# A head with batch 1 projected in the shared expert's banks, and other bank pairs and load order at its end

**Profiler page.** The page is one execution under the profiler, slowest core; times in us unless marked ns, Lnnn a source line. Parts: engine busy times, 40 slices in busy tenths (PEclk is TensorE's granted clock), DMA queues, the critical chain, the costliest instruction groups (busy, mean ns, idle before and its releaser), DMA issues.

```text
span 428.4 us, 8668 instructions
## 1 busy us (share of the span) xinstructions
PE 358.5 (84%) x2768; PEld 266.1 (62%) x2768; DVE 242.9 (57%) x649; ACT 202.9 (47%) x367; POOL 146.1 (34%) x168
## 2 busy tenths in 40 slices
PE   1545184898999999899877889999999999999981
PEld 1333163687878888788766756666665666666651
DVE  4745662796978897978585543333333333333330
ACT  3715441785868686767233523433333343434340
POOL 3410405273544537241430003342422433333332
PEclk9856579799999999999999999999999999999998
DMA  7980211263543625570714543534544445434300
GB/s 221 373 227 15 49 38 53 49 191 91 143 147 79 221 63 209 64 236 7 240 54 137 150 99 49 75 52 61 62 56 62 62 60 62 65 45 69 41 7 0
DMA packets 60251, 42.65 MB, mean 100 GB/s; under 512 B 46000, under 2 KB 57520, under 8 KB 58800
## 3 DMA queue, kind: packets, MB, share of 16 engines
q1 hardware_dynamic: 50880, 31.47, 28.3%
q0 software_dynamic: 9328, 10.63, 15.0%
HBM read 19.10 MB, written 12.75 MB: 74 GB/s over the span
## 4 chain that ended last, share of the span: by engine, by line
PE 50%; DVE 14%; issue 14%; POOL 10%; DMA 5%; ACT 3%; SPq 3%; POOLq 1%; DVEq 0%; ACTq 0%
PE bU L203 13%; PE bG L203 13%; PE bQ L203 8%; PE bV L203 8%; POOL x_rows L400 5%; PE bK L594 4%; DMA xT<-rows 3%; PE bK L203 2%; DVE we L1016 2%; DVE ab L942 2%; PE bD L203 1%; POOL xs L380 1%; DVE al L947 1%; POOL y L372 1%; DVE work L901 1%
## 5 line engine op out<-in xcount | busy, mean ns | idle before, releaser
L437 POOL DMA_INDIRECT out_y<-xn,dst_row x39 | 60.6, 1554 | 140.4 <-DMA out_y<-xn,dst_row 89.0
L942 DVE SCALAR_TENSOR_TENSOR ab<-bU,sg 128x512 f32<-128x512 f32 x71 | 48.9, 689 | 53.0 <-PE bU L203 52.5
L400 POOL DMA_INDIRECT x_rows<-rows,slot_u x32 | 42.4, 1324 | 62.4 <-DVE slot_u L1011 38.3
L704 ACT ACTIVATE sg<-bG 128x512 f32<-128x512 f32 x71 | 42.0, 591 | 39.0 <-PE bG L203 38.9
L1222 DVE TENSOR_TENSOR al<-bK,ah 128x512 f16<-128x512 f32 x39 | 27.0, 692 | 55.4 <-ACT ah L814 55.4
L203 PE MATMUL bG<-we,work 128*128 x234 | 56.9, 379 | 0.3 <-DVE wd L1016 0.3
L203 PE MATMUL bU<-we,work 128*128 x234 | 56.9, 379 | 0.0
L203 PEld LDWEIGHTS bU<-we,work 128*128 128x128 f16 x234 | 22.9, 98 | 27.6
L203 PE MATMUL bD<-ws_h,ah 128*128 128x256 f16 x128 | 24.9, 277 | 12.1 <-DVE al L947 12.0
L947 DVE TENSOR_TENSOR al<-ab,ah 128x512 f16<-128x512 f32 x32 | 22.0, 686 | 22.9 <-ACT ah L711 22.9
L203 PEld LDWEIGHTS bG<-we,work 128*128 128x128 f16 x234 | 22.9, 98 | 19.3 <-issue 0.6
(11 more groups left out here) (188 smaller groups left out, 749.5 us busy)
## 6 DMA issues: line engine op xcount, KB each, us to landing
stage<-in_w_expert SPq DMA_DIRECT2D x8, 1536.0 KB, 7.5
we<-in_w_shared SPq DMA_DIRECT2D x3, 1024.0 KB, 10.9
xs<-bo POOLq DMA_DIRECT2D x8, 256.0 KB, 3.8
out_y<-xs SPq DMA_DIRECT2D x8, 256.0 KB, 3.2
xs<-in_x SPq DMA_DIRECT2D x1, 1536.0 KB, 17.2
x_rows<-we SPq DMA_DIRECT2D x9, 132.0 KB, 4.3
wd<-in_w_att SPq DMA_DIRECT2D x1, 776.0 KB, 6.3
work<-x_rows SPq DMA_TRANSPOSE x39, 2.8
```

Source lines behind the costliest of these rows:

```text
L400: pool.indirect_dma_start(xrows, bass.IndirectOffsetOnAxis(ap=slot_u[q][:, t, k:k + 1], axis=0), rows2[q][:, t, :].bitcast(U16), None).the ...
L437: pool.indirect_dma_start(out_rows, bass.IndirectOffsetOnAxis(ap=dst_row[:, b:b + 1], axis=0), ya[b % NY], None, bounds_check=NT * P - 1, ...
L704: act.activation(sg[q][:], bG[:], ACT.Silu, scale=1.0 / WS).then_inc(S["sg_done"], 1)
L942: dve.scalar_tensor_tensor(out=ab[q][:], in0=bU[:], scalar=1.0 / WS, in1=sg[q][:], op0=ALU.mult, op1=ALU.mult).then_inc(S["a_done"], 1)
```

**Starting point.**

- median of the runs: 430.23 us
- profiled execution's own time: 430.11 us
- its span in the trace: 428.4 us
- mean granted TensorE clock over the span: 0.944
- TensorE busy: 358.5 us, 84% of the span
- VectorE busy: 242.9 us, 57%
- ScalarE busy: 202.9 us, 47%
- GpSimd busy: 146.1 us, 34%

**Computes.**

```python
q, k, v = xn @ Wq.T + bq, xn @ Wk.T + bk, xn @ Wv.T + bv      # xn = layernorm(x)
phi_q, phi_k = elu(q) + 1, elu(k) + 1
context = phi_q * cumsum(phi_k * v, axis=1) * SCALE
x = x + context @ Wo.T + bo
h = layernorm(x)
top_logits, top_indices = top_k(h @ router_w, 2); scores = softmax(top_logits)
for e in range(8):                                             # rows of h sent to expert e
    g, u = split(rows @ w1[e], 2); out = (silu(g) * u) @ w2[e]
shared = silu(h @ w_gate) * (h @ w_up) @ w_down                # 1024 inner columns
x = x + sum(scores * out) + shared
```

**Patch.**

- Batch 1 is projected into bG, bU and bD, from a turned tile of its own that lies in expert 0's place of wd. TensorE projects batches 0 and 1 before the first attention output. Projections go in the order k, v, q. Its norm uses the tiles of set 1, in steps on VectorE with the power on GpSimd.
- Loads: the attention's weights come in three pieces; x of batch 1 ahead of the second; gate ahead of up; x of batch 2 by itself; the down weights and the rest of x are issued behind the transposes of batch 1.
- The loop starts at i = 3. Iteration 2 is written out, with batch 0's shared parts ahead of batch 2's attention output.
- Expert weights are loaded in three pieces, each when its part of the staging tile is free. The last expert's load is issued behind the padding rows.
- In the last two batches the odd shared parts use bK and bV, and the last batch's down product uses bT.
- The plan on VectorE is in three parts: blocks' experts and rows, padding, holds; the second and third stand later, between steps of the last batch. `ranks(B - 1)` stands one part later.

```diff
-        xT1 = sb("xT1", [P, 2 * KC, L], F16)
+        xT1 = [sb("xT1", [P, 2 * KC, L], F16),
+               wd[:, 0, :, :, :].rearrange("p c s n -> p (c s n)")[:, 0:2 * KC * L].rearrange("p (c l) -> p c l", l=L)]
...
+        qkv = [{"k": bK, "v": bV, "q": bQ}, {"k": bG, "v": bU, "q": bD}]
+        gu = [(bG, bU), (bK, bV)]
...
-        SHARED = [(1, 0), (0, 0), (0, 1), (1, 1), (2, 0), (2, 1)]
+        SHARED = [(0, 0), (1, 0), (2, 0), (0, 1), (1, 1), (2, 1)]
...
+        def turned1(i):
+            return xT1[1 if i == 1 else 0]
+
+
+        def projected(i, m):
+            return qkv[1 if i == 1 else 0][m]
+
+
+        def before(i):
+            return 1 if i == 2 else i
+
+
+        def gate_up_banks(i, f):
+            return gu[f % 2 if i >= B - 2 else 0]
+
+
+        def down_bank(i):
+            return bT if i == B - 1 else bD
...
             sp.dma_start(xs[:, 0:TB, :], xv[0]).then_inc(S["x0_in"], 16)
             sp.dma_start(stage_att[:, 0:KC * D], w_att[:, 0:KC * D]).then_inc(S["att_k_in"], 16)
             sp.dma_start(bias[:], w_bias).then_inc(S["bias_in"], 16)
-            sp.dma_start(stage_att[:, KC * D:AW], w_att[:, KC * D:AW]).then_inc(S["att_in"], 16)
             sp.dma_start(xs[:, TB:2 * TB, :], xv[1]).then_inc(S["x1_in"], 16)
+            sp.dma_start(stage_att[:, KC * D:2 * KC * D], w_att[:, KC * D:2 * KC * D]).then_inc(S["att_v_in"], 16)
+            sp.dma_start(stage_att[:, 2 * KC * D:AW], w_att[:, 2 * KC * D:AW]).then_inc(S["att_in"], 16)
             sp.dma_start(bo[:], w_bo.to_broadcast((P, D))).then_inc(S["bo_in"], 16)
-            for m, part_in in ((1, "up_in"), (0, "gate_in"), (2, "down_in")):
+            for m, part_in in ((0, "gate_in"), (1, "up_in")):
                 sp.dma_start(stage_sh[:, m * KC * FS:(m + 1) * KC * FS], w_shared[:, m, :]).then_inc(S[part_in], 16)
-            sp.dma_start(xs[:, 2 * TB:NT, :].rearrange("p (b t) d -> p b t d", t=TB),
-                         x[2:B].rearrange("b (t p) d -> p b t d", p=P)).then_inc(S["x_in"], 16)
-            sp.dma_start(stage[:], w_expert[0]).then_inc(S["ex_in"], 16)
+            sp.dma_start(xs[:, 2 * TB:3 * TB, :], xv[2]).then_inc(S["x2_in"], 16)
+
+            def load_weights(e):
+
+                for j in range(3):
+                    if e >= 1:
+                        sp.wait_ge(S["ex_hi"], 3 * (e - 1) + j + 1)
+                        sp.wait_ge(S["ex_lo"], 3 * (e - 1) + j + 1)
+                    cols = slice(j * W1 // 2, (j + 1) * W1 // 2) if j < 2 else slice(W1, EW)
+                    sp.dma_start(stage[:, cols], w_expert[e][:, cols]).then_inc(S[f"ex_in{j}"], 16)
 
             def turn1(i):
 
                 sp.wait_ge(S["l1_done"], i + 1)
-                sp.wait_ge(S["v_ps"], i)
+                if i >= 2:
+                    sp.wait_ge(S["q_ps"], before(i))
                 for t in range(TB):
-                    sp.dma_start_transpose(xT1[:, :, t * P:(t + 1) * P], rows1[:, t, :, :].rearrange("p s d -> p (s d)")
+                    sp.dma_start_transpose(turned1(i)[:, :, t * P:(t + 1) * P], rows1[:, t, :, :].rearrange("p s d -> p (s d)")
                                            ).then_inc(S["xT1_in"], 16)
 
             def turn2(i):
@@ -264,27 +297,27 @@
                     sp.dma_start_transpose(xT2[i % 3][:, :, t * P:(t + 1) * P], rows2[i % 2][:, t, 0:2 * D]
                                            ).then_inc(S["xT2_in"], 16)
 
-            def load_weights(e):
-
-                sp.wait_ge(S["ex_hi"], 3 * e)
-                sp.wait_ge(S["ex_lo"], 3 * e)
-                sp.dma_start(stage[:], w_expert[e]).then_inc(S["ex_in"], 16)
-
             def save(i):
 
                 sp.wait_ge(S["x2_done"], i + 1)
                 sp.dma_start(outv[i], xs_of(i)).then_inc(S["out_saved"], 16)
 
-            for i in range(B):
+            turn1(1)
+            sp.dma_start(stage_sh[:, 2 * KC * FS:3 * KC * FS], w_shared[:, 2, :]).then_inc(S["down_in"], 16)
+            sp.dma_start(xs[:, 3 * TB:NT, :].rearrange("p (b t) d -> p b t d", t=TB),
+                         x[3:B].rearrange("b (t p) d -> p b t d", p=P)).then_inc(S["x_in"], 16)
+            turn1(2)
+            turn2(0)
+            load_weights(0)
+            turn2(1)
+            for i in range(2, B):
                 if i >= 3:
                     save(i - 3)
                 if i < B - 1:
                     turn1(i + 1)
                 turn2(i)
-                if i >= 2:
-                    load_weights(i - 1)
+                load_weights(i - 1)
             save(B - 3)
...
+            load_weights(B - 1)
...
+            def pow1(i):
+
+                pool.wait_ge(S[f"first{i}"], 5)
+                pool.tensor_tensor(y0[i][:], ve[i][:], minus_half[:], ALU.pow).then_inc(S["pow1"], 1)
...
+            pow1(0)
             for q in range(2):
                 pool.memset(rows2[q][:, :, 2 * D:RW], 0.0).then_inc(S["rows_clear"], 1)
             pool.memset(zero_row, 0).then_inc(S["rows_clear"], 1)
             pool.wait_ge(S["rows_clear"], 3)
             token_ids(0)
             token_ids(1)
+            pow1(1)
             pool.wait_ge(S["bo_in"], 16)
             add_bo(0)
-            for i in range(B):
+            add_bo(1)
+            norm1(2)
+            pow2(0)
+            add_bo(2)
+            norm1(3)
+            pow2(1)
+            add_bo(3)
+            to_rows(0)
+            pow2(2)
+            token_ids(2)
+            to_rows(1)
+            for i in range(3, B):
                 if i < B - 1:
                     norm1(i + 1)
                     add_bo(i + 1)
-                if i >= 2:
-                    token_ids(i)
+                token_ids(i)
                 pow2(i)
-                if i >= 1:
-                    to_rows(i - 1)
+                to_rows(i - 1)
             to_rows(B - 1)
...
-                for m, dst, done, free in ((0, bK, "k_ps", "rk_done"), (1, bQ, "q_ps", "rq_done"), (2, bV, "v_ps", "kv_done")):
-                    if i >= 1:
-                        pe.wait_ge(S[free], KC * i)
-                    elif m == 1:
-                        pe.wait_ge(S["att_lo"], 1)
+                for m, name, done, free in ((0, "k", "k_ps", "rk_done"), (1, "v", "v_ps", "kv_done"), (2, "q", "q_ps", "rq_done")):
+                    if i >= 2:
+                        pe.wait_ge(S[free], KC * before(i))
+                    elif i == 0:
+                        pe.wait_ge(S[("att_k_lo", "att_v_lo", "att_lo")[m]], 1)
                     wh, wl = att_w(wa_h, m), att_w(wa_l, m)
+                    x1, dst = turned1(i), projected(i, name)
                     for c in range(KC):
                         ins = product(pe, dst[:, c * L:(c + 1) * L],
                                       lambda k: wh[:, k, c * P:(c + 1) * P], lambda k: wl[:, k, c * P:(c + 1) * P],
-                                      lambda k: xT1[:, k, :], lambda k: xT1[:, KC + k, :], KC)
+                                      lambda k: x1[:, k, :], lambda k: x1[:, KC + k, :], KC)
...
-                for m, dst, done, free in ((0, bG, "g_ps", "sg_done"), (1, bU, "u_ps", "a_done")):
-                    if n >= 1:
+                for m, done, free, used in ((0, "g_ps", "sg_done", "rk_done"), (1, "u_ps", "a_done", "kv_done")):
+                    dst = gate_up_banks(i, f)[m]
+                    if n == 0:
+                        pe.wait_ge(S[used], KC * 2)
+                        pe.wait_ge(S["sh_lo"], m + 1)
+                    elif i < B - 2 or n == NP * (B - 2):
                         pe.wait_ge(S[free], n)
+                    elif n == NP * (B - 2) + 1:
+                        pe.wait_ge(S[used], KC * B)
+                    else:
+                        pe.wait_ge(S[free], n - 1)
+                    if n == 2:
+                        pe.wait_ge(S["sh_lo"], 4 + m)
...
-                if f == 0 and i >= 1:
+                if f == 0 and i == 0:
+                    pe.wait_ge(S["rq_done"], KC * 2)
+                elif f == 0 and i == B - 1:
+                    pe.wait_ge(S["x1_done"], B)
+                elif f == 0:
                     pe.wait_ge(S["x2_done"], i)
+                if i == 0 and f in (0, 2):
+                    pe.wait_ge(S["sh_lo"], 3 * (f // 2 + 1))
+                dst = down_bank(i)
...
-            pe.wait_ge(S["att_k_lo"], 1)
             project(0)
+            project(1)
             attend_out(0)
-            project(1)
+            project(2)
             attend_out(1)
             route(0)
             pe.wait_ge(S["const_pool"], 8)
-            for i in range(2, B):
+            gate_up(0, 0)
+            gate_up(0, 1)
+            ranks(0)
+            down(0, 0)
+            gate_up(0, 2)
+            attend_out(2)
+            route(1)
+            down(0, 1)
+            gate_up(0, 3)
+            ranks(1)
+            down(0, 2)
+            for i in range(3, B):
                 j = i - 2
                 project(i)
-                if i == 2:
-                    ranks(0)
```

(267 more changed lines are left out.)

68 lines of the change are left out of this document (22 added, 46 removed).

**Estimate beforehand.** Routed blocks keep TensorE busy to the end, so the end moves with their start. 430.2 less 22 (head) and 5.5 (tail), middle 0, gives 402.7; fixed engine orders may lose another us or so: 404 us, range 394 to 415.

**After the run.** The kernel now needs 5.9% less time.

| | before | after |
|---|---|---|
| median of 4 runs beside each other | 430.39 us (430.11 to 430.6) | 405.0 us (403.49 to 405.84) |
| profiled execution's own time | 430.11 us | 404.77 us |
| its span | 428.4 us | 403.0 us |
| mean granted TensorE clock | 0.944 | 0.98 |

The ratio of after to before is 0.9407, 95% interval 0.9377 to 0.9436: 25.4 us faster, against 404 predicted.

What follows compares the result with a forecast made beforehand.

Steps and rivals of the forecast that it cites:

- The head: Up to batch 3's projection: TensorE waits shrink by 18 and 4 us, 22 us gained, that projection from about 66 us.
- Batch 2's rows no longer wait for the one large load of x: Head: the large load was taken to hold batch 2's rows, with TensorE idle 10.0 us ahead of batch 2's projection.
- Batch 1's projection straight after batch 0's, in other banks: Head: batch 1's projection, at 29.73 us before, follows batch 0's directly, with the transposes ahead of the bulk loads; no own size.
- the first two waits: Head: TensorE's 10.1 us for context tiles of batches 0 and 1 and 10.0 ahead of batch 2's projection; 18 us gone.
- the 8.1 us for the activation's low part: TensorE's idle time for the activation's low part, counted in the head, 6.8 us in one wait; 4 us counted as gone.
- batch 0's shared products were to fill a wait: Head: batch 0's shared products fill TensorE's wait for batch 2's context; no size of its own.
- The middle: From 87.73 to 204.74 us, five iterations of 23.4 us whose order stays: 0 us.
- The way to the other side: Loop's GpSimd chain: head hands over rows and norms late, gains nothing, last expert's load late: 433 us; chance of slower 0.04.
- The tail: From 204.74 to 247.38 us, behind the loop: TensorE idle 9.8 us, a little over half gained, 5.5 us.
- the last expert's weights in thirds: Tail: the last expert's weights come as each staging part is freed; part of the 5.5 us, no own size.
- The bank pairs: Tail: two bank pairs take waits for VectorE away; part of the 5.5 us, no own size.
- comes 3 us late: Tail, within the way to the other side: the last expert's load, queued behind the padding rows, comes 3 us late.

**Why the prediction came out right in the sum, and which steps did not.**

The kernel took 405.0 us, 404 was predicted. The main cause of the gain is that batch 2's norm, rows, transposes and projection now stand in the time of batch 1, on all five engines. With this one thing put back, batch 2 prepared only behind batch 1's context, batch 3's projection starts at 80.90 us instead of 66.72, 14.2 us of the 21.0 gained there (87.73 before), and the kernel takes 419.89 us. The new order of loads gives most of the rest: alone, on the kernel before, it brings batch 3's projection forward by 6.1 us (81.60), and the kernel takes 425.18 us beside 431.43. So batch 3's projection goes from 87.73 to 81.60 us with the new loads, to 80.90 with all but batch 2's new place (0.7 us for the rest), and to 66.72 with it. These are single traces, and one program's differ by up to 2.5 us at this point; 14.2 and 6.1 us are more than that, 0.7 is not. With the waits the granted clock changes too: up to the first shared product it is 0.91 instead of 0.69, and the same products take 5.1 us less there. With batch 2 late it is 0.78 up to that point, and they take 2.5 us more than in the kernel after.

**The head, forecast 22 us, measured 21.0.** The size holds, three steps under it do not.

- *Batch 2's rows no longer wait for the one large load of x.* Wrong. With the loads alone changed, TensorE's wait ahead of batch 2's projection stayed at 10.01 us, as it was (10.03). VectorE of the kernel before shows why: in the rows below it takes batch 2's statistics at 41.59 us without a wait for data. The low part of batch 2's rows stands behind the norm steps of batch 1, which wait 2.26 us for GpSimd, and starts at 50.66. The engines' order held it, not the load.

```profile
41.59 0.75 DVE L839 BATCH_NORM_STATS2 st<-xs 128x6 f32<-128x256 f32 x2
...
50.00 0.16 DVE L868 TENSOR_TENSOR nt<-y 128x2 f32<-128x2 f32 x1 [2.26 <-POOL y L372]
...
50.66 0.69 DVE L887 TENSOR_TENSOR rows<-xn,rows 128x512 f16<-128x512 f32 x1
```

- *Batch 1's projection straight after batch 0's, in other banks.* Half right. It starts at 20.76 us (29.73 before), but the banks show no share: with batch 1 in the old banks it starts at 20.24, and the kernel takes 405.86 us. In both it waits for its transposes (4.53 and 4.85 us) and for no bank. Nor do the transposes stand ahead of all bulk loads, as the prediction had it: gate, up and x of batch 2 are issued before them, and only the down weights and the rest of x behind.
- *Of the first two waits, 20.1 us, 18 are gone; of the 8.1 us for the activation's low part, 4.* The first size holds for the waits and lacks a term; the second was wrong; the two errors cancel, and that the sum is right is in part luck. Up to the first shared product 22.4 us were gained, 4 more than counted: TensorE's idle time fell by 17.3 us, near the 18 forecast, and the other 5.1 us are the same products at the higher granted clock, for which the prediction had no term. Of the 8.1 us, only the wait of 6.8 lies in the head; the other 1.3 stand ahead of the first product behind the loop. The stretch from the first shared product to batch 3's projection, in which batch 0's shared products were to fill a wait, did not get shorter but 1.4 us longer (26.4 to 27.7): two waits of 1.55 and 6.8 us became five, of 1.85, 1.79, 1.57, 1.37 and 3.61 us. The longest, for `member`, has in part the same origin as the old one, GpSimd's scatters ahead of its norm steps. GpSimd scatters batch 0's rows from 55.85 to 61.1 us (66.75 to 71.7 before), batch 2's norm step on GpSimd stands behind that, and VectorE stands 1.64 us for this step; the rest of the 3.61 us is VectorE's own work ahead of `member`:

```profile
59.85 1.24 POOL L436 DMA_INDIRECT x_rows<-rows,slot_u  x1 [0.30 <-issue]
61.12 0.73 POOL L408 TENSOR_TENSOR y<-ve,minus_half 128x2 f32<-128x2 f32 x1
```
```profile
61.89 0.16 DVE L989 TENSOR_TENSOR nt<-y 128x2 f32<-128x2 f32 x1 [1.64 <-POOL y L408]
...
64.60 0.17 DVE L1108 TENSOR_TENSOR member<-oh 128x16 f16<-128x16 f32 x1
```

**The middle, forecast 0, measured 2.1 us lost.** The five iterations took 119.1 us instead of 117.0. All of it lies in the first, 25.3 us (66.72 to 92.02) against 23.3 (87.73 to 111.01); the later ones keep 23.4. The way to the other side that the prediction named, that the head hands over with GpSimd behind, is real at a small size. GpSimd's scatter of batch 1 starts 0.2 us ahead of batch 3's projection in the kernel before (87.52 and 87.73) and 3.3 us behind it in the kernel after (69.98 and 66.72); from the next iteration on scatters and projections both come every 23.4 us. Two more traces go the same way: with the loads alone the scatter starts 0.6 us ahead (80.96 and 81.60) and the first iteration takes 22.1 us; with batch 2 prepared late it starts 3.7 us behind (84.61 and 80.90) and the iteration takes 25.7. So it is not batch 2's new place that brings the loss. That the late scatter is what costs the 2.1 us is read from these traces and is not shown: no run took it away. The lower clock at that point is not needed for it: with the banks put back the full clock was granted from 66 to 72 us (1.00, against 0.73), and the first iteration took 25.7 us all the same.

**The tail, forecast 5.5 us, measured 6.3.** The size holds (TensorE stood 8.3 us there before, not 9.8, and 2.6 after); of the two reasons given, one falls, and the other, the last expert's weights in thirds, was not tried by itself. The bank pairs were to take the waits for VectorE away; with one pair the tail takes 36.5 us instead of 36.3. The waits are VectorE's own lateness, and a second bank only moves them to the next product that needs its result. What carries the tail are two other parts, and each is needed. With VectorE's old order behind the loop (the plan ahead of and directly behind one part's products, expert splits ahead of the low parts), and the router, ranks and choice of the last batch in their old places, the tail takes 43.6 us and the kernel 411.8; with the last expert's load ahead of the padding rows again, 41.9 us and 414.15. Each put back alone costs about the whole gain (7.3 and 5.6 us of 6.3), so they are not terms that add. The places of the router, ranks and choice were not put back by themselves. The prediction named the load's place only as a danger ("comes 3 us late"); it was a gain, because SyncE issues in order: in the kernel before it stood at expert 6's last split until 229.82 us, and the eight padding writes, which ScalarE needs done before it can fill that place, started only at 231.68 (200.85 in the kernel after).

```profile
229.82 0.33 SPq L271 DMA_DIRECT2D stage<-in_w_expert  x1
230.58 0.34 SPq L291 DMA_DIRECT2D x_rows<-we  x1
231.68 7.46 SPq L296 DMA_DIRECT2D x_rows<-we  x8
```

**The end.** The routed blocks took 181.0 and 180.9 us, as forecast: the end moved with their start.

By the Trainium skill, "DMA: Bandwidth & Descriptors", section on queues, rings and completion order, the descriptors on one DMA engine's ring are consumed in ring order. The trace of before agrees: batch 1's transposes, issued behind the bulk loads, took 7.54 us to land, at 29.69 us, when the loads had just ended; batch 0's second ones, with no bulk load ahead of them, took 2.50.

```profile
22.15 7.54 DMA xT<-rows
...
42.14 2.50 DMA xT<-rows
```

**What to carry to other kernels.**

A wait that the profile calls "issue" ahead of a product is followed back through every engine that prepares its input; here the load looked guilty and the engines' fixed orders were, and a run with the loads alone told them apart. Where waits fall away and the granted clock of the stretch is low, the products themselves may get shorter too (5.1 us here). Extra banks help only where a bank is what is waited for: with either second set taken away the kernel stayed within 2 us (405.86 and 406.73 against 405.0, on a chip that took 1 us more before), and its own stage within 0.5 us. Put a wait that can stand long behind all issues that others need from the same queue.

**What the runs showed of the hardware that was not expected.**

One program differed by up to 3.7 us between executions up to the end of its loop: this came at 185.45, 185.85, 187.82 and 189.19 us in four traces (and at 186.77 in a fifth, with other banks for batch 1). Of that, up to 2.5 us stand at batch 3's projection. The rest comes with GpSimd's scatters: at the same place, the first of four took 1.75 us in one trace and 3.49 in another. The iteration with the longer one took 24.5 us instead of 23.4, once in the trace of 187.82 and twice in that of 189.19; a third one there, in the last iteration, cost nothing. Why it takes longer is open. The kernel after, and the slowest trace:

```profile
92.23 1.75 POOL L436 DMA_INDIRECT x_rows<-rows,slot_u  x1 [5.15 <-DVE slot_u L1132]
```
```profile
93.32 3.49 POOL L437 DMA_INDIRECT x_rows<-rows,slot_u  x1 [5.15 <-DVE slot_u L1132]
```

The granted clock differs too. From 66 to 72 us it was 0.57 in the slowest, 0.72 or 0.73 in three and 1.00 in the one with other banks, so TensorE ran at the lower level of 1.2 GHz for part of that stretch in four of five, though it had stood 3.6 us for `member` just ahead of it in all five. From 30 to 40 us it was 0.66 to 0.83. The kernel before the change lay within 0.5 us of itself in one series and within 3.8 and 3.5 us in the two others, so a difference under 1% of the time needs the stages, or several rounds.
